# Sums moved between GpSimd, ScalarE and the DMA queue in a fused scan and attention kernel

### Which function is being tuned?

```python
# scan, for every token t; h has 256 channels x 16 states
A_bar = jnp.exp(dt_t[:, :, None] * A)
h = A_bar * h + dt_t[:, :, None] * B_t[:, None, :] * x_t[:, :, None]
y_t = jnp.einsum('bdn,bn->bd', h, C_t)
...
x = x + y + x_norm * D_param
...
# attention over experts, on the normalised x; rw are the gating weights
rw = _gating(hidden_states, sim_matrix, gates)
q = jnp.einsum('bte,bted->btd', rw, jnp.einsum('btc,ecd->bted', hidden_states, q_proj))
k, v = ...   # the same with k_proj and v_proj
attn = jnp.einsum('bqk,bkd->bqd', jax.nn.softmax(causal(q k^T * scale), -1), v)
mixed = attn[:, :, None, :] * rw[..., None]
x = x + jnp.einsum('bted,edc->btc', mixed, o_proj)
```

### What does the change do?

Three things are done. First, in the sums of `yside`: ScalarE writes state 0 directly into `yside`, the skip term `y_next` is added later by a transfer, and states 4 and 7 are added by transfers instead of GpSimd instructions. Second, the experts' sum is kept in two parts: experts 0 to 7 in `acc`, experts 8 to 15 in `qkv`, the latter begun by ScalarE; a transfer on GpSimd's queue adds `acc` to `qkv` in step 4, and the q and k transposes wait for it. Third, TensorE does experts 6 and 7 ahead of `pt23` in step 12, and expert 8 ahead of `pv` in step 13.

```diff
-EXPERT_AHEAD = (6, 9, 10, 11, 12)
+EXPERTS_AHEAD = {6: 1, 9: 1, 10: 1, 11: 1, 12: 2, 13: 1}
-FIRST_EXPERT = 6
+SECOND_SUM = 8
...
-    ("project", "e6.0:1 e6.1:3"), ("attend", "pt23:0"), ("project", "e7.0:2 e7.1:1"),
-    ("attend", "pv:3"), ("project", "e8.0:2 e8.1:1"),
+    ("project", "e6.0:1 e6.1:3 e7.0:2 e7.1:1"), ("attend", "pt23:0"),
+    ("project", "e8.0:2 e8.1:1"), ("attend", "pv:3"),
...
+BY_DMA = [4, 7]
+SKIP_AT = 4
+BY_POOL = [n for n in OFF[1:] if n not in BY_DMA]
...
+            def sums_done(i, n):
+                wait(pool, added_c, added(i, n))
+                wait(pool, landed_c, landed(i, n))
+
             def add_c(i, n):
-                wait(pool, scaled_c, scaled(i, n))
-                if n == 0:
-                    pool.wait_ge(y_begun, (i + 1) * 16)
-                    wait(pool, read_out, i * READS)
+                pool.wait_ge(scaled_c, scaled(i, n))
+                if n > 1:
+                    sums_done(i, n - 1)
+                if n in BY_DMA:
+                    g.dma_start(yside[:], ytmp[:, n % 2], accum_op=ALU.add).then_inc(landed_c, 16)
                 else:
-                    wait(pool, added_c, scaled(i, n) - 1)
-                g.tensor_tensor(yside[:], y_next[:, 1:4, :] if n == 0 else yside[:], ytmp[:, n % 2],
-                                ALU.add).then_inc(added_c, 1)
+                    g.tensor_tensor(yside[:], yside[:], ytmp[:, n % 2], ALU.add).then_inc(added_c, 1)
+
+            def add_skip(i):
+                pool.wait_ge(y_begun, (i + 1) * 16)
+                pool.wait_ge(added_c, added(i, SKIP_AT - 2))
+                g.dma_start(yside[:], y_next[:, 1:4, :], accum_op=ALU.add).then_inc(landed_c, 16)
...
+                    if "attend" in on and n == 4:
+                        for k in range(2):
+                            wait_read(pool, i, f"e{NE - 1}.{k}")
+                        g.dma_start(qkv[:], acc[:], accum_op=ALU.add).then_inc(merged, 16)
...
-                        if n - 2 in OFF:
+                        if n - 2 in OFF[1:]:
                             add_c(i, n - 2)
+                        if n == SKIP_AT:
+                            add_skip(i)
...
                         if n == 6:
+                            if "scan" in on:
+                                pool.wait_ge(landed_c, landed(i, SKIP_AT - 2))
...
-                wait(act, added_c, i * SCALES + max(n - 1, 0))
+                if n == 0:
+                    wait(act, read_out, i * READS)
+                elif n == 1:
+                    wait(act, added_c, added(i - 1, NS))
+                elif n - 2 in BY_DMA:
+                    act.wait_ge(landed_c, landed(i, n - 2))
+                elif n - 2 in BY_POOL:
+                    act.wait_ge(added_c, added(i, n - 2))
...
-                    ins = a.activation(ytmp[:, n % 2, t - 1, :], ...
+                    ins = a.activation((yside if n == 0 else ytmp[:, n % 2])[:, t - 1, :], ...
...
+            def start_sum(i, e):
+                for k in range(2):
+                    what = f"e{e}.{k}"
+                    wait_filled(act, i, what)
+                    for t in (2 * k, 2 * k + 1):
+                        ins = a.activation((acc if e == 0 else qkv)[:, t, :], shared(i, what)[:, (t % 2) * QKV:(t % 2 + 1) * QKV],
+                                           ACT.Copy, scale=rws[:, t, e:e + 1])
+                    ins.then_inc(freed(i, what), 1)
...
-                    if "project" in on and n == FIRST_EXPERT:
+                    if "project" in on and n == 6:
                         wait_read(act, i, "logit")
+                        wait(act, merged, (i - 1) * 16)
+                        start_sum(i, 0)
...
+                    if "project" in on and n == 13:
+                        start_sum(i, SECOND_SUM)
...
-                if e == NE - 1 and "attend" in stages_of(i - 1):
-                    wait_filled(dve, i - 1, "pv")
...
-                        dst = qkv if e == NE - 1 else acc
+                        dst = qkv if e > SECOND_SUM else acc
...
-                                                     in1=acc[:, t, :], op0=ALU.mult, op1=ALU.add)
+                                                     in1=dst[:, t, :], op0=ALU.mult, op1=ALU.add)
...
-                        if e > 0:
+                        if e not in (0, SECOND_SUM):
                             combine(i, e)
...
-                        for k in range(2):
-                            wait_read(pe, i, f"e{NE - 1}.{k}")
+                        pe.wait_ge(merged, (i - 1) * 16)
...
-                    for e in experts[:1] if n in EXPERT_AHEAD else []:
+                    for e in experts[:EXPERTS_AHEAD.get(n, 0)]:
...
-                    for e in experts[1:] if n in EXPERT_AHEAD else experts:
+                    for e in experts[EXPERTS_AHEAD.get(n, 0):]:
```

More of the change, by code:

```diff
@@ L147, in scaled, with added, landed @@
     return b * SCALES - (SCALES if n < 0 else 0) + sum(1 for state in OFF if state <= n % NS)
+def added(b, n):
+    return (b + 1) * len(BY_POOL) if n < 0 else b * len(BY_POOL) + sum(1 for state in BY_POOL if state <= n)
+def landed(b, n):
+    return 16 * (b * (1 + len(BY_DMA)) + (1 if n >= SKIP_AT - 2 else 0) + sum(1 for state in BY_DMA if state <= n))
 def step(steps, name, b):
@@ L267, in scan_attention_kernel @@
         read_out = sem("read_out")
-        scaled_c, added_c = sem("scaled_c"), sem("added_c")
+        scaled_c, added_c, landed_c = sem("scaled_c"), sem("added_c"), sem("landed_c")
         act_proj = sem("act_proj")
@@ L272, in scan_attention_kernel @@
         rw_stored, rw_spread = sem("rw_stored"), [sem(f"rw_spread{k}") for k in range(2)]
+        merged = sem("merged")
         v_twice, y_begun = sem("v_twice"), sem("y_begun")
@@ L560, in scale_c @@
                         act.wait_ge(read_out, read_by_vector(i, n, 0))
-                    ins = a.activation(ytmp[:, n % 2, t - 1, :], hT[t // 2][:, t % 2 * D:(t % 2 + 1) * D], ACT.Copy,
+                    ins = a.activation((yside if n == 0 else ytmp[:, n % 2])[:, t - 1, :], hT[t // 2][:, t % 2 * D:(t % 2 + 1) * D], ACT.Copy,
                                        scale=cs[:, i % 2, t, n:n + 1])
@@ L864, in readout @@
                 if n == NS - 1:
-                    dve.wait_ge(added_c, (i + 1) * SCALES)
+                    dve.wait_ge(added_c, added(i, NS))
                 for t in (2 * k, 2 * k + 1) if n == NS - 1 else (0,):
```

### Where does the old version spend its time?

One profiled execution on the slowest core, in us unless ns is written; L12 is line 12 of the kernel. 1 busy time (PEld: TensorE's weight loads), 2 busy tenths in 40 slices (PEclk: granted clock), 3 DMA queues, 4 the chain that ended last, 5 costly groups with the idle time before them and its releaser, 6 DMA issues.

```text
span 1444.1 us, 29495 instructions
## 1 busy us (share of the span) xinstructions
PE 1257.4 (87%) x10743; PEld 1092.7 (76%) x10743; DVE 1290.8 (89%) x2808; ACT 893.0 (62%) x1902; POOL 1265.5 (88%) x621
## 2 busy tenths in 40 slices
PE   3445969899998989999898989989898998989998
PEld 1334857888787877878787887878787887878886
DVE  7888999999999999999999999999999999999651
ACT  3756658575766758575775857576675847666201
POOL 4989979999999999999999999999999999997222
PEclk8555989999999999999999999999999999999998
DMA  7040404325160513316060432516051341603032
GB/s 257 15 161 1 149 1 133 75 74 149 30 192 9 164 51 123 99 31 192 19 182 23 140 82 56 166 31 192 1 169 53 108 115 30 178 16 61 16 78 70
DMA packets 65923, 133.32 MB, mean 92 GB/s; under 512 B 4401, under 2 KB 54770, under 8 KB 57330
## 3 DMA queue, kind: packets, MB, share of 16 engines
q1 hardware_dynamic: 63474, 123.03, 27.8%
q0 software_dynamic: 2304, 8.39, 3.1%
HBM read 113.58 MB, written 9.44 MB: 85 GB/s over the span
## 4 chain that ended last, share of the span: by engine, by line
PE 48%; DVE 30%; issue 10%; ACT 5%; POOL 5%; DMA 1%; DVEq 0%; SPq 0%; POOLq 0%; ACTq 0%
PE mb L1105 21%; DVE h L850 13%; PE hT L1092 8%; PE mb L1124 5%; DVE acc L902 4%; PE mb L1133 4%; PE mb L1114 3%; PE mb L1211 3%; POOL v L455 2%; DVE y L869 2%; POOL yside L467 2%; PE mb L1227 2%; PE mb L1235 2%; ACT ytmp L561 2%; DVE late L869 1%
## 5 line engine op out<-in xcount | busy, mean ns | idle before, releaser
L455 POOL TENSOR_TENSOR v<-u,bb 128x1024 f32<-128x1024 f32 x256 | 623.2, 2438 | 0.1
L850 DVE TENSOR_TENSOR_SCAN h<-abar,v 128x512 f32<-128x512 f32 x512 | 621.6, 1215 | 1.3 <-ACT abar L549 1.2
L549 ACT ACTIVATE abar<-dt,negA 128x512 f32<-128x512 f32 x512 | 355.5, 695 | 340.6 <-DVE h L850 335.5
L1105 PE MATMUL mb<-whi,xhi 128*128 128x192 f16 x2048 | 505.6, 247 | 1.0 <-DVE acc L902 0.8
L1105 PE MATMUL mb<-wlo,xhi 128*128 128x192 f16 x2048 | 505.5, 247 | 0.0
L1105 PE MATMUL mb<-whi,xlo 128*128 128x192 f16 x2048 | 505.3, 247 | 0.0
L467 POOL TENSOR_TENSOR yside<-yside,ytmp 128x768 f32<-128x768 f32 x224 | 425.4, 1899 | 70.1 <-ACT ytmp L561 69.3
L1092 PE MATMUL hT<-ident,h 128*128 128x128 f32 x2048 | 286.8, 286 | 133.7 <-ACT ytmp L561 79.9
L1092 PEld LDWEIGHTS hT<-ident,h 128*128 128x128 f32 x2048 | 240.3, 148 | 168.7 <-DVE h L850 136.5
L902 DVE SCALAR_TENSOR_TENSOR acc<-mb,rws,acc 128x192 f32<-128x192 f32 x896 | 313.4, 411 | 39.8 <-PE mb L1105 37.8
L561 ACT ACTIVATE ytmp<-hT,cs 128x256 f32<-128x256 f32 x720 | 286.7, 465 | 42.7 <-DVE y L869 24.5
(11 more groups left out here) (133 smaller groups left out, 1148.1 us busy)
## 6 DMA issues: line engine op xcount, KB each, us to landing
bb<-b_rows SPq DMA_DIRECT2D x64, 1024.0 KB, 9.1
late<-rw_rows SPq DMA_DIRECT2D x60, 512.0 KB, 7.4
xt<-x_dram SPq DMA_DIRECT2D x16, 512.0 KB, 6.0
y_next<-xt POOLq DMA_DIRECT2D x16, 512.0 KB, 4.5
out_dram<-outt SPq DMA_DIRECT2D x15, 512.0 KB, 2.9
late<-Wqkv_dram SPq DMA_DIRECT2D x1, 3072.0 KB, 11.9
v<-rw_rows SPq DMA_DIRECT2D x4, 512.0 KB, 9.8
wo<-Wo_dram SPq DMA_DIRECT2D x1, 1024.0 KB, 7.6
```

Of the source, the lines that this page charges most:

```text
L455: g.tensor_tensor(v[:, n % 4], u[:, i % 2], bb[:, n, :].unsqueeze(1).broadcast_to([P, CH, L]), ALU.mult).then_inc(v_done, 1)
L549: a.activation(abar[half][:], dt[:, i % 2, half, :], ACT.Exp, scale=negA[:, half, n:n + 1]).then_inc(abar_done, 1)
L850: w.tensor_tensor_scan(h[:, n % 2, half, :], abar[half][:], v[:, n % 4, half, :], 0.0, ALU.mult, ALU.add).then_inc(scan_done, 1)
L1105: ins = m.matmul(dst, s[:, xs, c, t * P:(t + 1) * P], wt[:, c, e * QKV:(e + 1) * QKV], start=j == 0, stop=j == len(parts) - 1)
```

### How long did it take before?

| what | value |
| --- | --- |
| time, median of 3 runs | 1447.1 us (1446.92 to 1447.91) |
| the profiled execution's own time | 1445.91 us |
| span of its profile | 1444.1 us |
| busy: TensorE, VectorE, GpSimd, ScalarE | 1257.4, 1290.8, 1265.5, 893.0 us |
| chain that ended last: TensorE, VectorE, issue, ScalarE, GpSimd | 48%, 30%, 10%, 5%, 5% |
| `v` products on GpSimd | 256, mean 2438 ns |
| sums into `yside` on GpSimd, line 467 | 224, mean 1899 ns |
| experts' sums on VectorE, line 902, into `acc` | 896, mean 411 ns |
| `y_next<-xt`, a transfer that adds, GpSimd's queue | 16, 512.0 KB each, 4.5 us from issue to landing |

### What happened to the run time?

The edit cost 3.1% of the run time.

The changed kernel takes 1492.56 us (median of 4 runs, 1489.17 to 1495.0) against 1447.01 us of the kernel before: a ratio of 1.0314, with a 95% interval of 1.0287 to 1.0342. It is slower by some 45 us.

A forecast was written before the change was run, and what follows sets the result against it. A chain of waits, on TensorE until about 758 us and then VectorE, was taken to bound the batch. 1447 - 22 + 7 + 4 gave 1436, taken as 1433 us since landings may hide; 8 in 10 between 1420 and 1454.

The forecast's parts named there:

- the chain: Chain of waits in an 83.0 us batch: on TensorE until about 758 us, on VectorE after it.
- expert 8 on ScalarE: Four operations leave VectorE just before its own chain begins: 1.5 us a batch, about 22 us over 15 overlapped batches.
- GpSimd's three sums: Sums taken from GpSimd, off the chain: three times 1.83 us leave, four issues of 0.84 us come.
- GpSimd is level with the chain: Merge to sum of state 14 takes 60 to 62 us, VectorE wants it after 60.8; about 7 us returned.
- VectorE's wait for the last sum: VectorE wants GpSimd's sum of state 14 at 765.8 us, after the gain at 764.3.
- one exposed landing of 4.5 us: In the drain, the merge adds an exposed landing of 4.5 us, entered in the sum as 4.
- The way to the other side: Landings over 4.5 us hold GpSimd at three transfers, last sum 3 us late each batch: about 1455 us; slower 0.27.

### Why was the prediction wrong?

The kernel became 45 us slower, where 14 us faster was forecast. The main cause: the transfer that joins the two halves of the experts' sum, the merge, was put into GpSimd's program ahead of work that did not need it. GpSimd stood 31.1 us in eight batches for expert 15, its later sums came late, and then the landings of the transfers into `yside` (the skip term and states 4 and 7) were exposed as well: ScalarE waited 36.2 us for GpSimd's sums and for landings in the same eight batches, where it had not waited before, and a batch took 84.4 us instead of 82.6. With that one transfer issued behind one product and one sum, and nothing else altered, the kernel took 1447.5 us instead of 1492.6. With the merge left in its place and the sums of `yside` back on GpSimd, it took 1451.6 us: the loss needs both the held GpSimd and the landings. What is left of the merge's cost is in the drain, the time behind the last batch's start, 15 us.

Point by point:

- That no engine but ScalarE had much idle time, and that the chain was held by TensorE and VectorE in turn, was read rightly. From this the prediction took that only work leaving VectorE would count. It counted 1.5 us a batch, 22 us in all, for expert 8 on ScalarE. This is the first step that failed. With expert 8 back on VectorE and no merge the kernel took 1431.9 us; the kernel before with TensorE's new order alone took 1432.0. With expert 8 on ScalarE and the merge issued later, so that GpSimd was not held, a batch took 81.5 us, no less than the 81.2 and 81.0 of those two kernels. No run shows a gain from moving expert 8; every run that moves it also has the merge, so the move was not timed alone. What holds the batch at 81 us then was not isolated.
- The prediction gave the new order of experts no price at all. It is the one part that paid: alone it took the kernel to 1432.0 us, 1.5 us a batch and about 15 us in all, because VectorE's waits for TensorE's expert results fell from 14.3 to 3.5 us in eight batches. The waits stood in the profile of before. The prediction quoted one of them, of 0.25 us, the last in its batch, and read it only as the place where VectorE's own chain begins.
- That GpSimd's three sums are off the chain was right: in a kernel that has the transfers into `yside` and the order, but not the merge, they are worth nothing, 1431.9 against 1432.0 us.
- The step that sank it was the price of holding GpSimd until expert 15 is summed: "GpSimd is level with the chain and may return a third of the gain, about 7 us". The way from the merge to the sum of state 14 was put at 60 to 62 us, where VectorE wanted the sum after 60.8; by the 62 us four fifths of the gain were gone, and not a third. It measured 62.2 to 63.7. That is a small error. The large one is that lateness was priced at one place only, VectorE's wait for the last sum. It was paid earlier, at ScalarE: with two `ytmp` buffers each transfer has to land before the state after next can be scaled, 1.7 us of waiting for each of 15 landings in eight batches. The softplus and the exponentials queued behind it, and VectorE's waits grew from 32.3 to 52.5 us, of which the last sum is 1.6.
- The merge and the landings can be priced only together. Taken at the moment when VectorE begins the last batch's first `xlo` operation, and against the order alone, the merge with the sums left to GpSimd came 5 us later, the transfers into `yside` without the merge 2 us earlier, and both together 42.5 us later. Adding up parts, as the prediction did, could not give this.
- The drain was put at one exposed landing of 4.5 us. It grew by 15.8 us, because the merge took up to 10.6 us while 2 MB of gating rows were on the DMA engines (share 0.99), and because TensorE, idle for 12 us, went on at a granted clock of 0.50, which made the transposes and matmuls right behind about 2 us longer. With the rows sent after the merge the drain was 6.4 us shorter, with no merge 14 us.
- The way to the other side named the transfers, at 1455 us, but through landings slower than 4.5 us. In the batches they were hardly slower: the medians were 3.9 us for the skip term and 4.3 for the two states, 4.7 in the eight batches looked at. Without the merge the two states took 4.5 us to land and ScalarE did not wait, and with the merge issued later also 4.5, with 2.8 us of waits in place of 25.7; the skip term took even 5.4 us there, in the kernel that was 45 us faster. So they were waited for because they were issued late.

On such a hold the Trainium skill says in its page "DMA: Bandwidth & Descriptors", in the section on the anatomy of a DMA on the GpSimd path, that DMA engines do not wait on semaphores and that any such wait happens on the issuing sequencer before dispatch. By that rule a transfer that has to wait stops the products and sums behind it; the trace agrees: GpSimd is idle for 3.80 us ahead of the merge at 543.97 us, until VectorE has summed expert 15.

### What carries over to other kernels?

A transfer issued from a compute engine takes its wait along into that engine's program, so put it where its input is already there, behind the work that does not need it; here, with transfers behind it that had to land in time, that was worth 45 us. Before adding transfers that must land within a buffer's reuse, ask what makes their issue late, since two delays that are each hidden can add up to one that is not. And time the parts of a bundled change alone: the one that looked like bookkeeping, the order of experts, was worth 1.0%, and the rest took it back and more.

### What did the runs show of the hardware?

The same 384 KB transfer that adds landed in 3.9 us in the batches and in 10.6 us behind 2 MB on another queue, and 4.4 us was the worst once that 2 MB waited. The Trainium skill says in "DMA: Bandwidth & Descriptors", under the heading that issuing engines are not separate DMA queues, that transfers of all issuing engines run on the same 16 DMA engines and interleave; the trace agrees, with a DMA share of 0.99 between 1436 and 1447 us while both were under way.

In that window TensorE was idle and the granted clock was 0.55; the eight transposes after it, at 0.50, took 1.91 us against 1.03 at 1.00 in the kernel before, and the sixteen matmuls of an output projection behind them 4.63 us against 3.62. So an exposed wait of 12 us cost about 2 us more in the work right behind it. Shortening the wait did not save that: with the rows sent after the merge TensorE was idle for 5.28 us, and the same work took 1.91 and 5.28 us.
